# A state-space stage reordered: loads by order of use on two queues, skip products behind the step sizes, and a decay made ahead

## The edit

- ScalarE's queue starts the loads of in_w, conv_w and norm_w, and SyncE's queue the others in a new order, with semaphores of their own for the weights that are turned (wb, wc, wd1, wd2), for skip_w and out_w, and for the per-channel vectors.
- The first chunk of inputs is normalised and turned ahead of the second one's statistics. skip_w and out_w are turned behind it, and VectorE copies them.
- The two skip products stand behind the step sizes. They go to the y banks as before, and ScalarE copies them out; one Silu for each chunk's gate follows in step 5.
- Exponentials and logarithms of the first chunk alternate by half. VectorE splits its work on B and C around the clamping of the step sizes.
- dbx(g) is made right ahead of scan(g), not a step sooner. The first sum over y starts with the direct product (x * W_D) as before; in the second chunk it starts with the first reduce, and the direct products come in steps 23 and 25.
- The first chunk's direct products stand in steps 0 and 1 (before: ahead of the loop), and the clamping of the second chunk's step sizes in step 11 (before: 10).
- The second chunk's convolution of the first half stands ahead of the loop, that of the other half in steps 0 and 1, its skip in steps 2 and 3 (before: 0 to 3, and 4 and 5).
- The decays of step 7 go to the free banks, in step 5; the Silu of the second chunk follows them (before: in step 7).
- The first chunk's projection is cut in two, in steps 19 and 21 (before: whole in 19), and its sum is added in step 22.

```diff
     b_bank, c_bank, abar_bank, y_bank, free_bank = bank[0], bank[1], bank[2:4], bank[4:6], bank[6:8]
+    AHEAD = 7
+    decay_bank = lambda g, e: free_bank[e] if g == AHEAD else abar_bank[e]
...
-        for name, _, src in loads[:2]:
-            sp.dma_start(w[name][...], src).then_inc(s_w_in, 16)
-        for name, _, src in loads[2:]:
-            sp.dma_start(w[name][...], src).then_inc(s_w, 16)
+        by_name = {name: src for name, _, src in loads}
         for name, at, rows in (("wb", 0, N_STATE), ("wc", N_STATE, N_STATE), ("wd1", 2 * N_STATE, R_DT)):
-            sp.dma_start(w["bcd"][at:at + rows, :, :], ins[name].rearrange("r (e p) -> r e p", p=P)).then_inc(s_w, 16)
+            sp.dma_start(w["bcd"][at:at + rows, :, :], ins[name].rearrange("r (e p) -> r e p", p=P)).then_inc(s_w_turned, 16)
+        sp.dma_start(w["wd2"][...], by_name["wd2"]).then_inc(s_w_turned, 16)
+        for name in ("skip_w", "out_w"):
+            sp.dma_start(w[name][...], by_name[name]).then_inc(s_w_out, 16)
+        for name in ("conv_b", "wd2_b", "A_log", "W_D"):
+            sp.dma_start(w[name][...], by_name[name]).then_inc(s_w, 16)
         for tile, src in per_core:
             sp.dma_start(tile[:, :], src.partition_broadcast(P)).then_inc(s_w, 16)
...
-        act.wait_ge(s_wT, 3)
-        nc.scalar.activation(skip_outT[:, :, :, :].rearrange("p a e d -> p (a e d)"), bank[2], ACT.Copy).then_inc(s_inT, 1)
+        act.wait_ge(s_xnT, 1)
+        nc.scalar.activation(xnT[:, PAD:PAD + CH], bank[4], ACT.Copy, scale=w["norm_w"][:, 0:1]).then_inc(s_xnT_sb[0], 1)
+        deviation(1)
         nc.scalar.activation(unused[:, 0:1], unused[:, 1:2], ACT.Silu)
-        act.wait_ge(s_w, loaded)
+        act.wait_ge(s_w, on_channel)
...
-        for e in range(HALVES):
-            act.wait_ge(s_skip, e + 1)
-            nc.scalar.activation(gate[:, 0, e, :], y_bank[e], ACT.Silu).then_inc(s_gate, 1)
...
+        def keep_skip(n, e, of):
+
+            act.wait_ge(s_skip, n * HALVES + e + 1)
+            nc.scalar.activation(gate[:, n, e, :], of, ACT.Copy).then_inc(s_gate_raw, 1)
...
             for e in range(HALVES):
-                if g:
-                    act.wait_ge(s_h, (g - 1) * HALVES + e + 1)
-                act.wait_ge(s_dt, n * HALVES + HALVES)
-                nc.scalar.activation(abar_bank[e], dt[:, n, e, :], ACT.Exp, scale=neg_a[:, e, it:it + 1]).then_inc(s_abar, 1)
+                if g == AHEAD:
+                    act.wait_ge(s_gate_raw, NCH * HALVES)
+                elif g:
+                    before = g - 2 if g == AHEAD + 1 else g - 1
+                    act.wait_ge(s_h, before * HALVES + e + 1)
+                act.wait_ge(s_dt, n * HALVES + e + 1)
+                nc.scalar.activation(decay_bank(g, e), dt[:, n, e, :], ACT.Exp, scale=neg_a[:, e, it:it + 1]).then_inc(s_abar, 1)

         def copy_c(g):
             act.wait_ge(s_crow, g + 1)
@@ -314,33 +341,44 @@

         copy_rank(0)
         nc.scalar.activation(neg_a[:, :, :], w["A_log"][:, :, :], ACT.Exp).then_inc(s_a, 1)
-        exponentials(0)
-        logarithms(0)
+        exponential(0, 0)
+        logarithm(0, 0)
+        exponential(0, 1)
+        logarithm(0, 1)
+        copy_c(0)
         act.wait_ge(s_a, 2)
-        copy_c(0)
         decay(0)
+        for e in range(HALVES):
+            keep_skip(0, e, y_bank[e])
         for g in range(STEPS):
-            if g + 1 < STEPS:
+            if g + 1 == AHEAD + 1:
+                decay(g + 1)
+                copy_c(g + 1)
+            elif g + 1 < STEPS and g + 1 != AHEAD:
                 copy_c(g + 1)
                 decay(g + 1)
-            if g in (2, 4):
-                e = g // 2 - 1
+            if g in (0, 2):
+                e = g // 2
                 act.wait_ge(s_conv, HALVES + e + 1)
                 nc.scalar.activation(xs[:, 1, e, :], free_bank[e], ACT.Identity, bias=w["conv_b"][:, e:e + 1]).then_inc(s_xs_raw, 1)
-            elif g in (5, 6):
-                e = g - 5
-                act.wait_ge(s_skip, HALVES + e + 1)
-                nc.scalar.activation(gate[:, 1, e, :], free_bank[e], ACT.Copy).then_inc(s_gate_raw, 1)
-            elif g == 7:
+            elif g in (3, 4):
+                e = g - 3
+                keep_skip(1, e, free_bank[e])
+            elif g == AHEAD - 2:
+                decay(AHEAD)
+                copy_c(AHEAD)
                 act.wait_ge(s_xs_raw, HALVES)
                 nc.scalar.activation(xs[:, 1, :, :], xs[:, 1, :, :], ACT.Silu).then_inc(s_xs, HALVES)
-                act.wait_ge(s_gate_raw, HALVES)
-                nc.scalar.activation(gate[:, 1, :, :], gate[:, 1, :, :], ACT.Silu).then_inc(s_gate, HALVES)
+                act.wait_ge(s_gate_raw, NCH * HALVES)
+                for n in range(NCH):
+                    nc.scalar.activation(gate[:, n, :, :], gate[:, n, :, :], ACT.Silu).then_inc(s_gate, HALVES)
             elif g == 9:
                 copy_rank(1)
             elif g == 11:
-                exponentials(1)
-                logarithms(1)
+                for e in range(HALVES):
+                    exponential(1, e)
+                for e in range(HALVES):
+                    logarithm(1, e)

     @block.vector
...
-        dve.wait_ge(s_wT, 4)
+        statistics(0)
+        normalised(0)
+        statistics(1)
+        dve.wait_ge(s_wT, 3)
...
-        def parts_of_bc(n):
+        dve.wait_ge(s_wT, 4)
+        nc.vector.tensor_copy(skip_outT[:, :, :, :].rearrange("p a e d -> p (a e d)"), bank[2]).then_inc(s_wT_sb, 1)
+        normalised(1)
+        dve.wait_ge(s_w, on_channel)
+        dve.wait_ge(s_w_in, first_loads)
...
-        parts_of_bc(0)
+        whole_bc(0)
+        dve.wait_ge(s_xnT, 2)
+        nc.vector.tensor_scalar(xnT[:, PAD + CH:PAD + TOK], bank[5], w["norm_w"][:, 0:1], None, ALU.mult).then_inc(s_xnT_sb[1], 1)
         clamped(0)
+        rest_of_bc(0)
         dve.wait_ge(s_a, 1)
         nc.vector.tensor_scalar(neg_a[:, :, :], neg_a[:, :, :], -1.0, None, ALU.mult).then_inc(s_a, 1)
         softplus(0)
         dve.wait_ge(s_dt, HALVES)
         nc.vector.tensor_tensor(dtx[:, 0, :, :], dt[:, 0, :, :], xs[:, 0, :, :], ALU.mult).then_inc(s_dtx, 1)
-        scaled_input(0)
         for g in range(STEPS):
-            if g + 1 < STEPS:
-                scaled_input(g + 1)
+            scaled_input(g)
             scan(g)
             if g == 9:
-                parts_of_bc(1)
-            elif g == 10:
+                whole_bc(1)
+                rest_of_bc(1)
+            elif g == 11:
                 clamped(1)
             elif g == 12:
                 softplus(1)
             elif g == SECOND + 1:
                 gated(0)
-            elif g == SECOND + 3:
+            elif g == SECOND + 6:
                 add_output(0)
...
                 pe.wait_ge(s_taps, e * K_CONV + k + 1)
                 i = nc.tensor.transpose(bank[e][:, k * P:(k + 1) * P], in_taps[:, k, e, :], ident[:, :])
             i.then_inc(s_wT, 1)
-        pe.wait_ge(s_w, loaded)
+        pe.wait_ge(s_w_turned, 64)
+        for e in range(HALVES):
+            nc.tensor.transpose(bank[3][:, E_SSM + e * 96:E_SSM + (e + 1) * 96], w["bcd"][:, e, :], ident[:96, :96])
+            i = nc.tensor.transpose(bank[3][:R_DT, e * P:(e + 1) * P], w["wd2"][:, e, :], ident[:, :])
+        i.then_inc(s_wT, 1)
+
+        def turned_inputs(n):
+
+            pe.wait_ge(s_xn, n + 1)
+            for t in range(CT):
+                i = nc.tensor.transpose(bank[4 + n][:, t * P:(t + 1) * P], xn[:, n * CT + t, :], ident[:, :])
+            i.then_inc(s_xnT, 1)
+
+        turned_inputs(0)
+        pe.wait_ge(s_w_out, 32)
         for e in range(HALVES):
             nc.tensor.transpose(bank[2][:, e * P:(e + 1) * P], w["skip_w"][:, e, :], ident[:, :])
             i = nc.tensor.transpose(bank[2][:, E_SSM + e * P:E_SSM + (e + 1) * P], w["out_w"][:, e, :], ident[:, :])
         i.then_inc(s_wT, 1)
-        for e in range(HALVES):
-            nc.tensor.transpose(bank[3][:, E_SSM + e * 96:E_SSM + (e + 1) * 96], w["bcd"][:, e, :], ident[:96, :96])
-            i = nc.tensor.transpose(bank[3][:R_DT, e * P:(e + 1) * P], w["wd2"][:, e, :], ident[:, :])
-        i.then_inc(s_wT, 1)
-
-        for n in range(NCH):
-            pe.wait_ge(s_xn, n + 1)
-            for t in range(CT):
-                i = nc.tensor.transpose(bank[4 + n][:, t * P:(t + 1) * P], xn[:, n * CT + t, :], ident[:, :])
-            i.then_inc(s_xnT, 1)

         def convolution(n, e, taps):

...
             for e in range(HALVES):
                 nc.tensor.matmul(z_banks[n][e], wd2T[:, e * P:(e + 1) * P], rank[:, :], start=True, stop=True).then_inc(s_z, 1)

-        def direct(n):
-
-            for e in range(HALVES):
-                nc.tensor.matmul(y_bank[e], diag_wd[:, e, :], xs[:, n, e, :], start=True, stop=False)
+        def direct(n, e):
+
+            nc.tensor.matmul(y_bank[e], diag_wd[:, e, :], xs[:, n, e, :], start=n == 0, stop=False)

         def row(g, first, out):

...
```

(112 more changed lines are left out.)

9 lines of the change are left out of this document (2 added, 7 removed).

## The computation

```python
xn = layernorm(x); xn = xn * rsqrt(mean(xn * xn) + EPS) * norm_w
skip = xn @ skip_w.T                        # 256 channels
x = xn @ in_w.T
x = silu(conv_b + sum(xp[:, k:k + L] * conv_w[:, k] for k in range(4)))
delta = softplus((x @ wd1.T) @ wd2.T + wd2_b)
Bt, Ct = x @ wb.T, x @ wc.T                 # 16 states
A = -exp(A_log)
def step(h, (dt, b_t, c_t, x_t)):           # lax.scan over 1024 tokens
    h = exp(dt[:, :, None] * A) * h + (dt * x_t)[:, :, None] * b_t[:, None, :]
    return h, einsum('ben,bn->be', h, c_t)
y = (y + x * W_D) * silu(skip)
out = resid + y @ out_w.T
```

## Where the time went without the edit

| | before |
|---|---|
| time, median of 3 runs | 464.54 us (461.1 to 465.04) |
| the profiled execution: its own time / its span | 462.3 us / 460.6 us |
| PE, DVE, ACT, POOL busy, whole span | 384.1, 287.2, 231.4, 174.8 us |
| state-space stage, 0 to 185 us: PE, DVE, ACT, POOL busy | 140.47, 141.37, 86.11, 108.42 us |
| granted clock, 0 to 20 us / 20 to 36.86 us / 36.86 to 60 us | 1.00 / 0.83 / 0.72 |

### Its profile

The page is one execution under the profiler, slowest core; times in us unless marked ns, Lnnn a source line. Parts: engine busy times, 40 slices in busy tenths (PEclk is TensorE's granted clock), DMA queues, the critical chain, the costliest instruction groups (busy, mean ns, idle before and its releaser), DMA issues. The chain is left out here.

```text
span 460.6 us, 7463 instructions; the slowest of 8 cores (442.3 to 460.6 us)
## 1 busy us (share of the span) xinstructions
PE 384.1 (83%) x1801; PEld 185.7 (40%) x1822; DVE 287.2 (62%) x458; ACT 231.4 (50%) x410; POOL 174.8 (38%) x262
## 2 busy tenths in 40 slices
PE   2986997886787784899677988999999999996597
PEld 1532433232342222467533424244334344273466
DVE  5248896998699994235757767767577766102224
ACT  4253567364354441464256462667675756843170
POOL 3402775578689771012343535011052412051000
PEclk9986887688688887799968888788888888899879
DMA  4700000000000000000006146100000000000000
GB/s 97 124 1 1 1 0 1 0 3 1 0 0 0 3 0 0 1 1 1 11 0 206 47 145 203 52 0 1 2 2 1 1 1 2 1 1 1 0 1 14
DMA packets 15464, 10.67 MB, mean 23 GB/s; under 512 B 6633, under 2 KB 12385, under 8 KB 15424
## 3 DMA queue, kind: packets, MB, share of 16 engines
q1 hardware_dynamic: 15424, 10.20, 8.4%
HBM read 7.08 MB, written 2.59 MB: 21 GB/s over the span
## 5 line engine op out<-in xcount | busy, mean ns | idle before, releaser
L1481 DVE TENSOR_REDUCE att_top<-ps 128x2 f32<-128x1024 f32 (+2 forms) x72 | 86.9, 1223 | 32.3 <-PE ps L1607 21.1
L1413 ACT ACTIVATE att_pT<-ps 128x512 f32<-128x512 f32 (+2 forms) x160 | 80.5, 555 | 41.0 <-PE ps L1675 33.4
L260 POOL TENSOR_TENSOR ssm_h<-ssm_h,ssm_c_rows 128x512 f32<-128x512 f32 x64 | 80.6, 1272 | 17.0 <-DVE ssm_h L429 12.2
L547 PE MATMUL ps<-ssm_h,ident 128*128 128x512 f32 x128 | 75.7, 722 | 1.1 <-POOL ssm_h L260 1.1
L307 ACT ACTIVATE ps<-ssm_dt,ssm_neg_a 128x512 f32<-128x512 f32 x64 | 44.0, 691 | 58.8 <-DVE ssm_h L429 58.2
L1607 PE MATMUL ps<-k_stack,q_stack 128*128 128x512 bf16 (+2 forms) x221 | 49.8, 344 | 4.3 <-DVE att_top L1481 1.9
L1675 PE MATMUL ps<-q_stack,k_stack 128*128 128x512 bf16 (+3 forms) x181 | 50.3, 367 | 3.0 <-ACT att_pT L1413 1.8
L1329 POOL TENSOR_SCALAR_AFFINE_SELECT att_pT<-att_pT 128x512 f32<-128x512 f32 x32 | 20.2, 637 | 79.9 <-ACT att_pT L1413 79.8
L415 DVE TENSOR_TENSOR ssm_dbx<-ssm_dtx,ps 128x1024 f32<-128x1024 f32 x32 | 39.0, 1220 | 14.4 <-PE ps L528 11.2
L1690 PE MATMUL ps<-att_pT,att_v_group 128*32 128x512 f32 (+3 forms) x384 | 46.7, 566 | 0.3 <-POOL att_pT L1329 0.3
L547 PEld LDWEIGHTS ps<-ssm_h,ident 128*128 128x128 f32 x128 | 28.4, 229 | 30.6 <-issue 28.8
(11 more groups left out here) (265 smaller groups left out, 485.7 us busy)
## 6 DMA issues: line engine op xcount, KB each, us to landing
stack_rows<-parts_then_experts SPq DMA_DIRECT2D x12, 192.0 KB
q_stack<-stack_rows SPq DMA_DIRECT2D x6, 200.0 KB
k_stack<-stack_rows SPq DMA_DIRECT2D x6, 200.0 KB
parts_then_experts<-in_L_ffn_W SPq DMA_DIRECT2D x2, 512.0 KB
parts_then_experts<-in_L_ffn_w SPq DMA_DIRECT2D x1, 1024.0 KB
x_sb<-in_L_attn_resid SPq DMA_DIRECT2D x2, 256.0 KB, 3.5
att_v_next<-att_xl SPq DMA_DIRECT2D x1, 508.0 KB
ssm_w_in_w<-in_L_attn_in_w SPq DMA_DIRECT2D x1, 128.0 KB, 3.2
```

The source lines that it names most:

```text
L260: nc.gpsimd.tensor_tensor(v, v, c_rows[:, g % BUFS, :], ALU.mult).then_inc(s_hc, 1)
L547: nc.tensor.matmul(y_bank[e], ident[:, :], h[:, g % BUFS, e, :], start=False, stop=g % N_STATE == N_STATE - 1).then_inc(s_red, 1)
L1413: nc.scalar.activation(to, keys_by_pair(k), ACT.Exp, scale=SCALE).then_inc(s_p, 1)
L1481: nc.vector.tensor_reduce(to, scores, AX.X, ALU.max).then_inc(s_max, 1)
```

## Expected

VectorE was taken to bound the state-space loop. 6.5 us ahead of the loop and 9.5 us in it make 16, less 1 for new waits, giving 449.5 us, 80% range 444 to 456.

## On the chip

New time over old: 0.9733, so faster.

| | before | after |
|---|---|---|
| time, median of 10 runs each | 463.75 us (461.1 to 465.04) | 451.45 us (450.76 to 463.5) |
| ratio, 95% interval | | 0.9733 (0.9717 to 0.9748) |
| profiled execution: its time / its span | 462.3 / 460.6 us | 449.29 / 447.6 us |
| core 4: first product dbx starts | 36.86 us | 31.85 us |
| core 4: last scans end | 172.36 us | 157.64 us |

The kernel is 12.3 us faster, 2.7%. The ratio leaves out executions in which the cores of one die took over 1% longer than the others at a lower clock, such as the one of 463.5 us; the profiled execution of before is one of them.

The account below looks back on a forecast made before the run.

Parts of the forecast that it names:

- VectorE's waits bound the stage: State-space stage: VectorE bounds the loop with its products and scans and idles where a row of B arrives late.
- Ahead of the loop: Chain before the loop: convolution start, skips, shorter VectorE pass and interleaved exponentials were to save about 6.5 us.
- the start of the convolution: Ahead of the loop: loads by order of use and inputs turned sooner start it near 11.5 to 12, saving 4 us.
- The skips: Ahead of the loop: two skip products, 2.27 us, leave the place ahead of the rank product, saving 2 us.
- the shorter chain to the first product: Ahead of the loop: VectorE's shorter first pass over B and C, against added scaling, and interleaved exponentials give 0.5 us.
- In the loop: State-space loop: fewer VectorE waits for rows of B and GpSimd save 9.5 us, before 1 off for new waits.
- the later product: In the loop: each product stands a scan later, so the 1.1 us wait for GpSimd's product should vanish.
- a cut projection: In the loop: cutting the first projection in two leaves about 0.5 of the 3.55 us wait behind it.
- a decay ahead: In the loop: a decay made ahead leaves about 0.9 of 3.49 us behind the second chunk's Silu and rank product.
- the later stages only shift: Behind the state-space stage: the stages there only shift.
- a lower clock in a denser stage could cost it all: Rival: denser TensorE gets a lower clock, rows lag 0.7 us in 32 steps, costing 22 us; slower by over 1%: 0.02.
- the waits for rows in steps 1 to 5: First five loop steps, where TensorE carries convolution pieces: about 1.0 of roughly 3.9 us of early waits should be left.

## Afterwards

### Why the prediction was right, and where its steps missed

The forecast was 449.5 us and the time is 451.45, in the range; the direction and about five sixths of the size hold (15 us forecast, 12.3 measured). The main cause is that VectorE, which sets the pace of the state-space stage, waits less. On the profiled core its idle time between the first product and the last scan fell from 15.5 to 5.8 us, with 119.98 us of work both times: 9.7 us. The work ahead of that became 5.0 us shorter. The waits over 0.15 us that went are 11.2 us for rows of B, 1.1 for a GpSimd product, 0.8 in front of the first sum and 0.4 of others. Of these 13.5 us, 9.7 shortened the loop (135.5 to 125.8 us), 1.0 is a new wait for a decay, and 2.8 are the sixteen new gaps of 0.17 us between a product and its own scan.

Below, the distance is the time from the first product to the start of the last scan. Cores fall into two groups by TensorE's clock in the stage: one product of the convolution takes 592 ns on some and 698 ns on the others.

- **That VectorE's waits bound the stage** was right. All eight cores now end it within 2.1 us of each other, while before the cores with the lower clock ended it up to 7.2 us behind the others.
- **Ahead of the loop, 6.5 us were forecast and 5.0 measured.** The mis-sized term is the start of the convolution: 11.5 to 12 us was estimated, 13.07 measured, so 2.8 us instead of 4. The late step is the first square root of the layer norm on ScalarE, at 9.07 us instead of 7.87. Its operand was ready by 6.88, but ScalarE was busy with the taps (in_w times conv_w). They start at 7.31 instead of 6.69, as they now also wait for norm_w, which they do not use; and six of them instead of four now stand ahead of the root. Each of the two costs 0.6 us. The inputs landed 4.7 us after their issue instead of 3.5, but that was not on this path. The skips (4.6 us less 2.8, so 1.8) and the shorter chain to the first product (0.4) came nearly as forecast. With the loads, the waits for them and the places of the turned inputs and of the skips put back, the first product came 4.5 us later (median of the cores). The Trainium skill, "DMA: Bandwidth & Descriptors", section "Queues, rings and completion order", says that the queues of SyncE and ScalarE each have one ring on each of the same 16 DMA engines, and that an engine takes the queues that have work in turn. The trace is in line with it: in the first microseconds, with both queues in use, the inputs took longer and norm_w 5.1 us instead of 3.2, while skip_w and out_w, asked for later, took 3.5 and 3.4 us as before (3.7 and 3.5). Whether one queue in the new order would be better was not tried.
- **In the loop, 8.5 us net were forecast and 9.7 measured, but the credit was wrong.** The prediction gave the later product only the 1.1 us of GpSimd, and the rest to moved work, among it a cut projection and a decay ahead. That the sum came near is partly luck. With the product order alone undone the distance was 129.7 to 131.1 us on the cores at 592 ns, against 124.2 to 125.3 after and 128.3 to 130.5 before. So without the later product the other moves bring nothing on these cores. With the product order alone, on the kernel before, it was 130.6 to 131.4. Neither half brings anything alone, both together bring 4.5 us in the mean. The later product is due one scan, 2.3 us, later, which covers the lateness of the row of B: with the order alone undone, the product of step 10 waited 4.0 to 5.5 us for its row, and after the change not at all. But what made the rows late then delays the decay, the step sizes and the sum that VectorE wants in the same steps, by 2.15, 3.27 and 2.02 us. Moving these is what the other half does.
- **That cutting the projection takes 3 us away** was wrong, in its effect and in its reading of the trace. With the projection whole in step 19 and its sum in step 22, the distance was as after the change; with the sum in step 19 too, 2 to 3 us were lost. The wait of 3.55 us before the product of step 20 was no wait for the projection, which started at 126.38 us, after the row (123.76) that the product took. The row stood behind a wait of 2.75 us for the first chunk's gate, the second chunk's direct products, from 117.53, and the sums. With the projection whole and the product early, but the direct products in steps 23 and 25, that wait was 0.7 to 0.8 us on the cores at 698 ns (2.9 to 3.6 before). So most of the 3.05 us that the prediction credited to the cut belongs to moving the direct products, or to the later product. The direct products were not put back alone.
- **That a decay ahead leaves about 0.9 us** was right: 1.0 is left, and 3.1 without it. The distance gained 1 to 2 us by it.
- **That the later stages only shift** holds to 1.8 us on the profiled core (280.6 to 282.4) and on five others, in both directions. On cores 2 and 3 these stages took 266.0 and 263.6 us before and 277.5 and 277.7 after; their mean clock there was 0.91 and 0.92 in that one profile before, and 0.85 after, and they set no end. The profiled core is the slowest in both profiles: its stage gained 14.8 us and the later stages gave 1.8 back, 13.0 between the two profiled executions, and the medians differ by 12.3.
- **That a lower clock in a denser stage could cost it all** did not come: the cores at 698 ns were granted 0.74 from 28 to 125 us before and 0.77 to 0.80 after.

On the cores at 698 ns the loop gained 8 to 10 us. There three parts undone together (the later product, the cut projection with its late sum, the decay ahead) returned 3 to 6 of them. The rest goes mostly to what stayed moved: in that run the wait before the product of step 20 was 0.7 to 0.8 us instead of 2.9 to 3.6, and the waits for rows in steps 1 to 5, where the second chunk's convolution stood, 1.5 instead of 3.6 to 3.9. The product order alone was not undone on such a core, and the direct products, the convolution and the clamping were not undone one by one, so exact shares stay open; a granted clock of 0.76 to 0.78 instead of 0.74 may have a part.

### What to carry to other kernels

Where an engine that sets the pace waits for an operand that another engine makes in program order, first look in the trace at what that engine did before the late operand: here the work that was blamed ran after it. Then ask whether the pace-setting engine can take the operand up one unit of its own work later; here that hid what cutting the projection into pieces was meant to. Then list everything else that it takes from the same engines in those steps (a sum, a step size, a decay), since the wait moved there in this kernel until those were moved as well. Undo such halves singly and in both directions before one of them gets the credit. And look whether early work waits for loads that it does not use, as the taps did here for norm_w; what separate waits would bring was not tried.

### What the runs showed of the hardware

With a second queue the loads of in_w and conv_w were issued 1.0 us sooner but took longer from issue to landing (3.8 us instead of 3.2, and 4.6 instead of 4.0), so on core 4 they landed only 0.4 to 0.5 us sooner. The inputs, still first on SyncE's queue, took 4.7 us instead of 3.5. On all eight cores the first half of the inputs landed at 4.8 to 5.2 us, against 4.0 to 4.7 before. And a scan of the second chunk that follows its own product starts 1.36 us after the product's start (95.72 to 97.08), against 1.14 when another scan's product stands between (133.15 to 134.29). In front of the next product nearly all of it is given back. Where other work follows the scan it is not: the step with the work on B and C took 6.98 us from product to product (64.76 to 71.74) after, and 6.82 (77.35 to 84.17) before.
